# Layer 2 of a two-layer graph kernel: two of the four softplus passes go from VectorE to GpSimd

### Which function is being tuned?

```python
def reference(x, adj, ...):
    h = max(layernorm(x), 0)
    x = x + L0(h, adj)                    # weights(adj) @ (h @ W + B)
    h = max(layernorm(x), 0)
    x = x + L1(h, adj)
    return x

def L1(x, adj, ...):
    h = relu(adj @ x @ gcn_w + gcn_b)
    h = layernorm(h) * ln_g + ln_b
    xc, z = split(h @ w_in)
    u = silu(conv4(xc) + conv_b)          # causal convolution with 4 taps
    dbc = u @ w_xp                        # 8 columns for dt, 16 of B, 16 of C
    dt = softplus(dbc[:, :8] @ w_dt + b_dt)
    dA = exp(dt[:, :, None] * A[None])
    dBu = dt[:, :, None] * B[:, None, :] * u[:, :, None]
    hst = dA * hst + dBu                  # scan over the rows, for 16 states
    y = (hst @ C + u * D_skip) * silu(z)
    return y @ w_out
```

### What was edited?

Softplus is computed as max(x, 0) + ln(1 + e), with e = exp(-|x|), and with the rounding error of 1 + e added back. Four passes over 128 x 1024 elements did that on VectorE ahead of item 15: `low` = (e + 1) - 1, `low` = e - `low`, `low` = `low` + ln(1 + e), and `dt` = max(x, 0) + `low`. Now the first stands ahead of item 14, where it waits for the exponential alone; GpSimd does the second in its step 14, ahead of its addition of item 13, and the third in its step 15, ahead of its addition of item 14; the last stands on VectorE behind item 15, just ahead of `dtu`. Four new semaphores order the passes.

```diff
--- before.py
+++ after.py
@@ -678,7 +678,11 @@
     bcs_ready = sem("bcs_ready")
     dt_ps = sem("dt_ps")
     dt_arg = sem("dt_arg")
+    soft_exp = sem("soft_exp")
+    low_ready = sem("low_ready")
+    low_diff = sem("low_diff")
     soft_ready = sem("soft_ready")
+    soft_sum = sem("soft_sum")
     dt_ready = sem("dt_ready")
     dtu_ready = sem("dtu_ready")
     b_here = sem("b_here")
@@ -698,10 +702,10 @@
     og_kept = sem("og_kept")
 
 
-    NORM, CONV, PARTS, SOFT = 1 + VARIANCE - 1 + NEWTON, H * TAPS, 5, 3
+    NORM, CONV, PARTS, SOFT = 1 + VARIANCE - 1 + NEWTON, H * TAPS, 5, 0
     OWN = NORM + CONV + PARTS + SOFT
 
-    A_OWN = 8
+    A_OWN = 7
 
     def walk(body, eng):
 
@@ -797,6 +801,15 @@
                     after(pool, dt_ready, g - 1)
                     last = xc[:, :, GR:GR + HIST]
                     nc.gpsimd.tensor_tensor(xc[:, :, 0:HIST], last, ones3, ALU.mult).then_inc(hist_ready, 1)
+                if k == 14 and prep_in(g):
+                    pool.wait_ge(low_ready, g)
+                    nc.gpsimd.tensor_tensor(low[:, :, :], sig[:, :, :], low[:, :, :], ALU.subtract
+                                            ).then_inc(low_diff, 1)
+                if k == 15 and prep_in(g):
+                    pool.wait_ge(low_diff, g)
+                    pool.wait_ge(soft_ready, g)
+                    nc.gpsimd.tensor_tensor(low[:, :, :], low[:, :, :], zr[:, :, :], ALU.add).then_inc(soft_sum, 1)
+
                 if k and items_in(g) and not tail(g):
                     add_item(g, par, k - 1)
                 if k == 0 and items_in(g - 1) and not tail(g - 1):
@@ -900,10 +913,10 @@
                 act.wait_ge(sz_ready, g)
                 nc.scalar.activation(sig[:, h, :], conv[:, h, :], ACT.Abs).then_inc(a_own, 1)
             if k == 13:
-                act.wait_ge(a_own, A_OWN * (g - 1) + 7)
-                exp_minus(sig[:, :, :], sig[:, :, :])
+                act.wait_ge(a_own, A_OWN * g)
+                nc.scalar.activation(sig[:, :, :], sig[:, :, :], ACT.Exp, scale=-1.0).then_inc(soft_exp, 1)
             if k == 14:
-                act.wait_ge(a_own, A_OWN * g)
+                act.wait_ge(soft_exp, g)
                 nc.scalar.activation(zr[:, :, :], sig[:, :, :], ACT.Ln, bias=1.0).then_inc(soft_ready, 1)
 
         def rates(g, par, k):
@@ -1026,18 +1039,17 @@
                 chain(nc.vector.tensor_copy(parts[2 * BC:, :], rest[2 * BC:3 * BC, :]), o + 5)
                 dve.sem_inc(bcs_ready, 1)
             o += PARTS
-            if (k, last) == (15, False):
-
-
-                dve.wait_ge(soft_ready, g)
-                chain(nc.vector.tensor_scalar(low[:, :, :], sig[:, :, :], 1.0, 1.0, ALU.add, ALU.subtract), o + 1)
-                chain(nc.vector.tensor_tensor(low[:, :, :], sig[:, :, :], low[:, :, :], ALU.subtract), o + 2)
-                chain(nc.vector.tensor_tensor(low[:, :, :], low[:, :, :], zr[:, :, :], ALU.add), o + 3)
-
+            if (k, last) == (14, False):
+
+                dve.wait_ge(soft_exp, g)
+                nc.vector.tensor_scalar(low[:, :, :], sig[:, :, :], 1.0, 1.0, ALU.add, ALU.subtract
+                                        ).then_inc(low_ready, 1)
+            if (k, last) == (15, True):
+
+                dve.wait_ge(soft_sum, g)
                 after(dve, da_ready, H * K * (g - 2))
                 nc.vector.scalar_tensor_tensor(out=dt[:, 1 - par], in0=conv[:, :, :], scalar=0.0,
                                                in1=low[:, :, :], op0=ALU.max, op1=ALU.add).then_inc(dt_ready, 1)
-            if (k, last) == (15, True):
                 dve.wait_ge(dt_ready, g)
                 after(dve, dbu_ready, H * K * (g - 2))
                 nc.vector.tensor_tensor(dtu[:, 1 - par], dt[:, 1 - par], u[:, :, :], ALU.mult
```

### What did one profiled run look like?

How to read it: one execution, slowest core, us unless ns; L and a number is a source line. 1 busy time by engine, 2 the same in 40 slices (tenths; PEclk the granted TensorE clock), 3 DMA queues, 4 the chain that set the end, 5 groups by cost and what they waited for, 6 DMA issues and landing times.

```text
span 3404.2 us, 44525 instructions
## 1 busy us (share of the span) xinstructions
PE 3169.0 (93%) x14016; PEld 1886.0 (55%) x14016; DVE 2960.2 (87%) x2872; ACT 2524.2 (74%) x2988; POOL 867.5 (25%) x604
## 2 busy tenths in 40 slices
PE   4999999999999999999999999999999999999975
PEld 4665555555555555556555555555555555555432
DVE  7888888888888888811699999999999999999998
ACT  5899999999999999944566566656565566556643
POOL 5300000000000000000244444444444444444455
PEclk9999999999999999999999999999999999999978
DMA  6566666666666666646555455545555555555300
GB/s 214 163 204 202 192 199 195 203 191 196 198 199 195 193 195 199 202 149 188 173 151 155 146 159 154 162 147 158 149 166 147 157 150 161 155 151 158 101 7 10
DMA packets 310914, 561.18 MB, mean 165 GB/s; under 512 B 12105, under 2 KB 46418, under 8 KB 310738
## 3 DMA queue, kind: packets, MB, share of 16 engines
q1 hardware_dynamic: 310738, 559.07, 55.3%
HBM read 550.64 MB, written 8.39 MB: 164 GB/s over the span
## 4 chain that ended last, share of the span: by engine, by line
issue 31%; PE 29%; ACT 16%; POOL 12%; DVE 10%; SPq 1%; DMA 1%; DVEq 0%; ACTq 0%; POOLq 0%
PE ps_layer L469 13%; POOL y L770 10%; ACT edge L268 7%; ACT edge L274 7%; PE ps_layer L457 5%; PE ps_layer L1125 5%; PE ps_layer L1111 3%; DVE hs L1064 3%; ACT edge L260 2%; DVE conv L991 1%; DVE hc L1072 1%; DVE adj_slot L336 1%; DVE ps_layer L1057 1%; DVE xc L1034 1%; POOL whole L781 1%
## 5 line engine op out<-in xcount | busy, mean ns | idle before, releaser
L934 ACT ACTIVATE whole<-ps_layer 128x512 f32<-128x512 f32 x1024 | 555.8, 594 | 637.7 <-PE ps_layer L1111 637.0
L1125 PE MATMUL ps_layer<-whole,h 128*128 128x512 f32 x2048 | 973.7, 598 | 0.0
L469 PE MATMUL ps_layer<-edge,msg 128*128 128x512 f32 x2048 | 938.3, 602 | 34.7 <-DVE yt L348 33.3
L770 POOL TENSOR_TENSOR y<-y,hc 128x1024 f32<-128x1024 f32 x224 | 578.4, 2582 | 881.5 <-DVE hc L1072 881.5
L342 DVE SCALAR_TENSOR_TENSOR edge<-edge 128x2048 f32<-128x2048 f32 x256 | 598.2, 2337 | 154.9 <-ACT edge L274 154.7
L1064 DVE TENSOR_TENSOR_SCAN hs<-da,state,ps_layer 128x512 f32<-128x512 f32 x512 | 626.2, 1265 | 4.0 <-ACT da L918 3.4
L469 PEld LDWEIGHTS ps_layer<-edge,msg 128*128 128x128 f32 x2048 | 375.5, 193 | 419.1 <-issue 417.6
L336 DVE SCALAR_TENSOR_TENSOR adj_slot<-adj_slot 128x2048 f32<-128x2048 f32 x256 | 589.8, 2304 | 19.4 <-DMA adj_slot<-in_adj_dram 18.2
L1111 PEld LDWEIGHTS ps_layer<-ident,adj_slot 128*128 128x128 f32 x4096 | 484.0, 142 | 211.9 <-issue 185.0
L457 PEld LDWEIGHTS ps_layer<-ident,adj_slot 128*128 128x128 f32 x4096 | 468.5, 143 | 179.4 <-issue 86.8
L268 ACT ACTIVATE edge<-ps_layer 128x1024 f32<-128x1024 f32 x512 | 514.3, 1096 | 41.5 <-PE ps_layer L457 40.7
(11 more groups left out here) (106 smaller groups left out, 1871.0 us busy)
## 6 DMA issues: line engine op xcount, KB each, us to landing
adj_slot<-in_adj_dram SPq DMA_DIRECT2D x512, 1024.0 KB, 5.3
x_both<-in_x_dram SPq DMA_DIRECT2D x16, 256.0 KB, 6.2
out_dram<-x_both SPq DMA_DIRECT2D x16, 256.0 KB, 6.2
og<-out_dram SPq DMA_DIRECT2D x16, 256.0 KB, 6.2
out_dram<-og SPq DMA_DIRECT2D x16, 256.0 KB, 6.0
b_bc<-in_L_gnn_B_dram SPq DMA_DIRECT2D x1, 512.0 KB, 15.8
w_in_sb<-in_L_gnn_w_in_dram SPq DMA_DIRECT2D x1, 256.0 KB
w_out_sb<-in_L_gnn_w_out_dram SPq DMA_DIRECT2D x1, 128.0 KB
```

The lines of the kernel that those rows point to most:

```text
L469: ins = nc.tensor.matmul(acc, msg[:, j, :], edge[:, k % EDGES, b * GR:(b + 1) * GR], start=(j == 0), stop=(j == N // P - 1))
L770: nc.gpsimd.tensor_tensor(v, v, hc[:, k % 2], ALU.add).then_inc(y_added, 1)
L934: nc.scalar.activation(whole[:, k % 2, b, :], bank(b % 2), ACT.Identity).then_inc(kept, 1)
L1125: ins = nc.tensor.matmul(acc, h2[:, j, :], whole[:, k % 2, b, :], start=first, stop=last)
```

### How long did it take before?

| what | value |
|---|---|
| time, median of 3 (lowest to highest) | 3407.25 us (3406.0 to 3409.21) |
| profiled execution: its time, its span | 3405.94 us, 3404.2 us |
| TensorE matmul busy | 3169.0 us (93%) |
| VectorE busy | 2960.2 us (87%) |
| ScalarE busy | 2524.2 us (74%) |
| GpSimd busy | 867.5 us (25%) |
| granted TensorE clock, mean | 0.978 |

### What happened to the run time?

The kernel now needs 1.3% less time.

The changed kernel takes 3362.07 us (median of 4, 3360.1 to 3363.86) against 3407.93 us for the kernel before (median of 4): 45.9 us less, a ratio of 0.9866 with a 95% interval of 0.9849 to 0.9883. The prediction was 3371 us, 3344 to 3402 us. The profiled execution of the changed kernel took 3362.68 us and shows a span of 3360.9 us, 43.3 us less than that of before.

What follows compares the result with a forecast made beforehand. VectorE was taken as the limit, TensorE close behind. Per pass, 4.5 us less 0.4 and 2.0 leaves 2.1, up to 4.1; 2.4 us was taken over fifteen passes, 36 us: 3371 us, 3344 to 3402 in 8 of 10 cases.

Steps and rivals of the forecast that it cites:

- VectorE is the limit: Where the change acts, VectorE is busy 96.0 of 100 us and sets the limit, with TensorE close behind at 94.9.
- 4.5 us a pass come off VectorE: Softplus's subtraction (3.27 us) and addition (1.23 us) leave VectorE; over fifteen passes it could give back 67 us.
- About 2.0 us a pass come back at dt or dtu: Where GpSimd adds items 14 and 15, dt or dtu probably meets an addition: 3.27 less 1.23, 2.0 us back.
- 0.4 us a pass for the wait on the exponential: Softplus's first pass must wait in step 14 for the exponential; a 0.92 us wait for da hides most, 0.4 us charged.
- GpSimd's own passes are free: GpSimd, over half idle, does subtraction, item 13 and addition in three times 2.36 us, and should end ahead of item 15.
- TensorE caps the gain near 3 us a pass: TensorE, only a few us from its own limit, caps the gain of each pass near 3 us.
- the addition of 0.3 us for the case that both `dt` and `dtu` slip past GpSimd: The gain per pass is 2.1 us, up to 4.1 if dt and dtu slip past GpSimd's additions; 2.4 us was taken.
- The strongest way to lose: Late dt blocks ScalarE and TensorE, some 1.5 us; dt and dtu both meet GpSimd, 2.0 each: 1 us a pass lost, 3422 us.

### Why was the prediction right?

The kernel became 45.9 us faster, 3407.93 to 3362.07 us, where 36 us had been forecast. Below, `dt` is the last pass of the softplus, `dtu` its product with `u` right behind it, and an item is VectorE's work for one of the 16 states. The main cause is that VectorE, which sets the pace of layer 2, has 63.0 us less to do over the 14 passes that have items beside a softplus, apart from the last one (a subtraction of 3.27 and an addition of 1.23 us in each), and gets 28.6 us back because `dtu` now meets an addition of GpSimd: 34.4 us net, against 35.3 us by which these passes became shorter. Another 4.9 us come from the end of the program. The two profiled executions differ by 43.3 us; the other 3.0 us of these lie ahead of the changed code, where the profiled executions of these kernels differ by up to 4.9 us among themselves.

- **VectorE is the limit** (predicted from its 96 of 100 busy us): right. Its busy time fell by 37.0 us over the 14 passes and the time by 35.3 us.
- **4.5 us a pass come off VectorE**: right, 45.8 + 17.2 us over 14 passes are 4.5 us. The forecast counted fifteen passes; it is 14 passes and the end of the program, where something else was gained.
- **About 2.0 us a pass come back at dt or dtu**: right, and it is `dtu`: 3.27 instead of 1.22 us. GpSimd's addition of item 15 is issued 0.16 us after `dt` begins, waits for it, and then runs ahead of `dtu`. When that addition was held until `dtu` was done, `dtu` took 1.23 us and the kernel 3353.3 us. The Trainium skill ("SBUF — State Buffer", section "Who interferes with whom") says that a VectorE instruction with two inputs in SBUF and a GpSimd instruction that reads SBUF exclude each other for their whole length, in the order of issue. This case's trace agrees: `dtu` (both inputs in SBUF) ends 1.09 us after the addition, while the scans, with one input in PSUM, keep 1.26 us in both kernels.
- **0.4 us a pass for the wait on the exponential**: wrong. The forecast started from a wait of 0.92 us before the scans of one pass; that was the only wait of its kind in the 14 passes of the kernel before, so it stood for no cost of each pass. In the changed kernel VectorE waited for the exponential 3 times in 16, 13.5 us in all, of which 11.84 us stand in the first group, which has no items beside it, and 1.23 us in the last. Without that charge the sum is 2.45 us a pass (4.5 less 2.05); 2.5 were measured. That the forecast of 2.4 lies so close is in part luck: the charge brought the sum down to 2.1 us, and the addition of 0.3 us for the case that both `dt` and `dtu` slip past GpSimd, which did not come about, made it good.
- **GpSimd's own passes are free**: right in what they cost, though not in when they end. The forecast had them end ahead of item 15. In the pass around 2305 us GpSimd's two passes and the addition between them took 7.0 us, as forecast, and ended 2.1 us after item 15 had begun, but still 2.7 us before `dt`. In the 14 passes `dt` never waited for them, and with both left out the kernel took 3363.94 us, the same time within some 5 us. `dt` waits for them only in the first group, which has no items beside it (5.44 us), and at the end of the program (1.18 us).
- **TensorE caps the gain near 3 us a pass**: not reached by the change (2.5 us), but a limit of this kind is there. With the meeting at `dtu` removed as well, the softplus cost VectorE 4.5 us a pass less than at first, and 3.4 us came through (1625.1 less 1577.6 us, over 14); for the rest VectorE idled longer, above all for the product that TensorE and ScalarE deliver to step 3 (22.0 us instead of 3.4 in the kernel before).
- **The strongest way to lose** (a late `dt` blocks ScalarE and TensorE, and both `dt` and `dtu` meet GpSimd; 3422 us): it did not happen here, since all that `dt` reads is there when item 15 ends, and only `dtu` meets GpSimd. It is real, though: with all passes kept on VectorE at the new places the addition delays `dt` by 1.35 us, `dt` and `dtu` take 3.17 and 3.40 us, TensorE waits 26.9 us for evictions, and the kernel took 3429.43 us.
- **Not foreseen: the end.** In the last pass with a softplus, item 15 now precedes `dt`, so GpSimd and TensorE finish that item's output while VectorE finishes the softplus. A wait of 6.07 us is gone, and the end is 4.9 us shorter. With the new places but all passes on VectorE it was 4.0 us shorter (99.7 against 103.7 us); with the passes on GpSimd and `dt` at the old place it was not shorter. So this part belongs to the place. It is half of the 9.9 us by which the forecast of 36 us fell short; the rest is of the size by which executions differ.

Neither half of the change does it alone. The new places by themselves cost 23.6 us. GpSimd's help with `dt` still ahead of item 15 brought 3402.05 against 3405.82 us, as VectorE waited 2.3 us a pass for GpSimd and then met its addition of item 14. Only with item 15 ahead of `dt` as well is there time for GpSimd's slower passes.

### What carries over to other kernels?

Work moved from a full engine to a slower idle one counts only if other work of the full engine stands between hand-over and use, long enough to cover the slower engine. Here the helper's chain took 7.0 us: with one item of about 5 us between, the full engine waited 2.3 us for it, and two items covered it with 2.7 us to spare. Then ask what the helper does next: where instructions of the two engines block each other, as GpSimd's and those of VectorE with both inputs in SBUF did here, see which instruction of the full engine stands right behind the point where the helper's next one is issued, and price that meeting (2.05 us here). A wait seen in one pass of a loop is checked against its sum over all passes before it enters a sum.

### What did the hardware show that was not expected?

The same meeting strikes very small instructions. The first step of the normalisation, 128 x 4 elements from SBUF, takes 0.17 us when alone, but had a median of 1.64 us in the kernels before and after. In one pass of the changed kernel GpSimd's addition and this step end together, at 2329.7 us:

```profile
2327.33 2.36 POOL L774 TENSOR_TENSOR y<-y,hc 128x1024 f32<-128x1024 f32 x1 [2.55 <-DVE hc L1084]
...
2328.07 1.65 DVE L78 TENSOR_TENSOR mean<-stats 128x4 f32<-128x4 f32 x1
```

When GpSimd's addition of item 15 was held until `dtu` was done, the median fell to 0.17 us: 9.0 us over 15 passes, where the kernel before spent 21.3 us. That is no gain by itself: VectorE now waits ahead of the normalisation (22.0 us in all) and comes to this step when GpSimd's addition is over. The two kernels' rows of that step, before and with the addition held:

```profile
L78 DVE TENSOR_TENSOR mean<-stats 128x4 f32<-128x4 f32 x15 | 21.3, 1420 | 0.5
```
```profile
L78 DVE TENSOR_TENSOR mean<-stats 128x4 f32<-128x4 f32 x15 | 9.0, 597 | 0.5
```
